# Head mixing of the image attention in two row halves of the array, with uneven sets of taps and the exponential's bias on ScalarE

### What is the reference?

```python
q = _conv1x1(x, wq, bq).reshape(Bq, NUM_HEAD, DIM_K, N).transpose(0, 1, 3, 2)
k = _conv1x1(x, wk, bk).reshape(Bq, NUM_HEAD, DIM_K, N)
...
att = jnp.einsum('bhnd,bhdm->bhnm', q, k) * SCALE
att = jnp.einsum('bhnm,gh->bgnm', att, w_th1) + b_th1[None, :, None, None]
att = jax.nn.softmax(att, axis=-1)
att = jnp.einsum('bhnm,gh->bgnm', att, w_th2) + b_th2[None, :, None, None]
net = jnp.einsum('bhnm,bhmd->bhnd', att, v)
net = net.transpose(0, 1, 3, 2).reshape(Bq, DH, Hq, Wq)
return _conv1x1(jax.nn.relu(net), w_proj, b_proj)
```

### Which lines change?

The 128 partitions of a block are reordered from (head, 16 queries) to (half, head, 8 queries). Mixing a tile of keys becomes two matmuls, one for each half of the array's rows, with 64 contracted rows, 128 weight columns and 64 streamed columns each, into two PSUM buffers of eight tiles; the copies write eight queries at a stride. ScalarE adds the bias that VectorE added. The head table is multiplied out once at the start, and the floor of the factor is taken off without the clamp at zero. The sets of taps of image 0 go 3, 1, 1, 3 to the blocks of a half pair. Image 1 has three mixing buffers.

```diff
     HEADS, QB, GQ = 8, 16, 64
     NJ = GQ // QB
     NPAIR = N // GQ // 2
     CH = 1024
     NCH = N // CH
-    MB = 4
-    NMB = N // PT // MB
-    MIXB = 2
+    ROWS = 2
+    QR = QB // ROWS
+    RP = P // ROWS
+    MB = N // PT // NCH
+    NUNIT = NCH * ROWS
+    MIXB = 2 if side else 3
     KEYT = N // PT
...
-        p_mix = r.ps("p_mix", [P, MIXB, MB, P])
+        p_mix = r.ps("p_mix", [P, MIXB, MB, HEADS, QR])
...
+            SETS_OF = ((0, 1, 2), (3,), (4,), (5, 6, 7))
...
-            def mix(n, j, m, unguarded):
-
-                if m % 2 == 0:
-                    pe.wait_ge(exp_done, NCH * n + m // 2 + 1)
+            def mix(n, j, c, unguarded):
+
+                pe.wait_ge(exp_done, NCH * n + c + 1)
+                free = NUNIT * n + ROWS * (c + 1) - MIXB if c else NUNIT * n
                 if not unguarded:
-                    pe.wait_ge(mix_copied, NMB * n + m - MIXB + 1)
+                    pe.wait_ge(mix_copied, free)
                 for t in range(MB):
-                    keys = (m * MB + t) * PT
-                    last = nc.tensor.matmul(p_mix[:, m % MIXB, t, :], prob[:, j % 2, keys:keys + PT],
-                                            mixw[:, j % 2, keys // CH, :, :].rearrange("p h q -> p (h q)"),
-                                            start=True, stop=True)
-                last.then_inc(mix_done, 1)
+                    keys = c * CH + t * PT
+                    for rg in range(ROWS):
+                        rows = slice(rg * RP, rg * RP + RP)
+                        last = nc.tensor.matmul(p_mix[:, (ROWS * c + rg) % MIXB, t, :, :].rearrange("p h q -> p (h q)"),
+                                                prob[rows, j % 2, keys:keys + PT],
+                                                mixw[rows, j % 2, c, :, :].rearrange("p h q -> p (h q)"),
+                                                start=True, stop=True, tile_position=(rg * RP, 0))
+                        if t == MB - 1:
+                            last.then_inc(mix_done, 1)
...
             def exps(n, parity, c):
 
+                act.wait_ge(chunk_top, NCH * n + c + 1)
+                nc.scalar.activation(bias[:, parity, c:c + 1], ntop[:, parity, c:c + 1], ACT.Identity,
+                                     bias=b1s[:, 0:1]).then_inc(bias_ready, 1)
                 act.wait_ge(bias_ready, NCH * n + c + 1)
                 nc.scalar.activation(prob[:, parity, c * CH:(c + 1) * CH], p_s[:, c % 2, :], ACT.Exp,
                                      bias=bias[:, parity, c:c + 1], accum_out=zs[:, parity, c:c + 1]).then_inc(exp_done, 1)
...
-            def copy_mix(n, m, j):
-
-                act.wait_ge(mix_done, NMB * n + m + 1)
-                nc.scalar.activation(att[:, j, m * MB:(m + 1) * MB, :, :].rearrange("p t h q -> p (t h q)"),
-                                     p_mix[:, m % MIXB, :, :].rearrange("p t k -> p (t k)"), ACT.Copy).then_inc(mix_copied, 1)
+            def copy_mix(n, u, j):
+
+                act.wait_ge(mix_done, NUNIT * n + u + 1)
+                c, rg = divmod(u, ROWS)
+                nc.scalar.activation(att[:, j, c * MB:(c + 1) * MB, :, rg * QR:(rg + 1) * QR],
+                                     p_mix[:, u % MIXB, :, :, :], ACT.Copy).then_inc(mix_copied, 1)
...
-                step.link(nc.vector.tensor_reduce(ntop[:, parity, c:c + 1], p_s[:, c % 2, :], AX.X, ALU.max, negate=True))
-                nc.vector.tensor_tensor(bias[:, parity, c:c + 1], ntop[:, parity, c:c + 1], b1s[:, 0:1],
-                                        ALU.add).then_inc(bias_ready, 1)
-
-            def row_top(parity, step):
-
+                nc.vector.tensor_reduce(ntop[:, parity, c:c + 1], p_s[:, c % 2, :], AX.X, ALU.max,
+                                        negate=True).then_inc(chunk_top, 1)
...
-                step.link(nc.vector.tensor_scalar(fac[:, :], fac[:, :], PROB_FLOOR, 0.0, ALU.subtract, ALU.max))
                 step.link(nc.vector.tensor_tensor(z[:, :], fac[:, :], zs[:, parity, :], ALU.mult))
                 step.link(nc.vector.tensor_reduce(zt[:, :], z[:, :], AX.X, ALU.add))
                 step.link(nc.vector.reciprocal(zt[:, :], zt[:, :]))
-                step.link(nc.vector.scalar_tensor_tensor(wz[:, :, :], fac[:, :].unsqueeze(2).to_broadcast([P, NCH, HEADS]),
-                                                         zt[:, 0:1], w2[:, :].unsqueeze(1).to_broadcast([P, NCH, HEADS]),
-                                                         ALU.mult, ALU.mult))
-                shape = [P, NCH, HEADS, QB]
-                nc.vector.tensor_tensor(mixw[:, parity, :, :, :], own_query[:, :, :].unsqueeze(1).to_broadcast(shape),
-                                        wz[:, :, :].unsqueeze(3).to_broadcast(shape), ALU.mult).then_inc(mixw_ready, 1)
+                step.link(nc.vector.tensor_scalar(share[:, :], fac[:, :], PROB_FLOOR, zt[:, 0:1], ALU.subtract, ALU.mult))
+                table = head_w[:, :, :].rearrange("p h q -> p (h q)").unsqueeze(1).to_broadcast([P, NCH, RP])
+                nc.vector.tensor_tensor(mixw[:, parity, :, :, :].rearrange("p c h q -> p c (h q)"), table,
+                                        share[:, :].unsqueeze(2).to_broadcast([P, NCH, RP]), ALU.mult).then_inc(mixw_ready, 1)
...
+            step.link(nc.vector.tensor_tensor(head_w[:, :, :], own_query[:, :, :],
+                                              w2[:, :].unsqueeze(2).to_broadcast([P, HEADS, QR]), ALU.mult))
...
-                        a = 2 * (half * NJ + j)
+                        sets = [8 * half + k for k in SETS_OF[j]] if side else []
                         top(n + 1, (j + 1) % 2, 2, step)
                         if side:
-                            weigh(i, a, step)
-                            join_corners(a, step)
+                            weigh(i, sets[0], step)
+                            join_corners(sets[0], step)
                         top(n + 1, (j + 1) % 2, 3, step)
-                        row_top((j + 1) % 2, step)
+                        row_top(n + 1, (j + 1) % 2, step)
                         if j == 0:
                             dve.wait_ge(q_loaded, 16 * grp + 16)
                         queries(qg[:, j * QB:(j + 1) * QB], (j + 1) % 2, step)
                         if side:
-                            sum_taps(i, a, step)
+                            sum_taps(i, sets[0], step)
                         if j == 1 and not first:
                             rectify(grp - 1, step)
-                        if side:
-                            weigh(i, a + 1, step)
+                        if side and len(sets) > 1:
+                            weigh(i, sets[1], step)
+                            join_corners(sets[1], step)
                         top(n + 2, j % 2, 0, step)
                         weights(n + 1, (j + 1) % 2, step)
-                        if side:
-                            join_corners(a + 1, step)
-                            sum_taps(i, a + 1, step)
+                        if side and len(sets) > 1:
+                            sum_taps(i, sets[1], step)
+                            weigh(i, sets[2], step)
+                            join_corners(sets[2], step)
                         top(n + 2, j % 2, 1, step)
+                        if side and len(sets) > 1:
+                            sum_taps(i, sets[2], step)
...
-    f["l2_bth1"] = np.repeat(o["b_th1"], 16).reshape(P, 1)
-    f["l2_th2"] = np.repeat(o["w_th2"].T, 16, axis=0)
-    f["l2_delta"] = np.tile(np.eye(16, dtype=np.float32)[None, :, None, :], (8, 1, 8, 1)).reshape(P, 8, 16)
+    f["l2_bth1"] = np.tile(np.repeat(o["b_th1"], 8), 2).reshape(P, 1)
+    f["l2_th2"] = np.tile(np.repeat(o["w_th2"].T, 8, axis=0), (2, 1))
+    f["l2_delta"] = np.tile(np.eye(8, dtype=np.float32)[None, :, None, :], (16, 1, 8, 1)).reshape(P, 8, 8)
```

More of the change, by code:

```diff
@@ L1056, in attention @@
         q0 = r.sb("q0", [P, 3 * QB])
-        qt = r.sb("qt", [P, HEADS, QB])
-        qt_h = r.sb("qt_h", [P, 2, HEADS, QB], F16)
-        qt_l = r.sb("qt_l", [P, 2, HEADS, QB], F16)
+        qt = r.sb("qt", [P, ROWS, HEADS, QR])
+        qt_h = r.sb("qt_h", [P, 2, ROWS, HEADS, QR], F16)
+        qt_l = r.sb("qt_l", [P, 2, ROWS, HEADS, QR], F16)
         w1 = r.sb("w1", [P, HEADS])
@@ L1062, in attention @@
         b1s = r.sb("b1s", [P, 1])
-        own_query = r.sb("own_query", [P, HEADS, QB])
+        own_query = r.sb("own_query", [P, HEADS, QR])
         w2 = r.sb("w2", [P, HEADS])
-        wz = r.sb("wz", [P, NCH, HEADS])
-        mixw = r.sb("mixw", [P, 2, NCH, HEADS, QB])
+        head_w = r.sb("head_w", [P, HEADS, QR])
+        share = r.sb("share", [P, NCH])
+        mixw = r.sb("mixw", [P, 2, NCH, HEADS, QR])
         wp = r.sb("wp", [P, 4, P])
@@ L1085, in attention @@
         q_loaded, q_used, x_loaded, stored = r.sem("q_loaded"), r.sem("q_used"), r.sem("x_loaded"), r.sem("stored")
-        qt_ready, s_done, bias_ready, exp_done = (r.sem(n) for n in ("qt_ready", "s_done", "bias_ready", "exp_done"))
```

(35 more changed lines are left out.)

### What does the profiler show before the change?

How to read it: one execution, slowest core, us unless ns; L and a number is a source line. 1 busy time by engine, 2 the same in 40 slices (tenths; PEclk the granted TensorE clock), 3 DMA queues, 4 the chain that set the end, 5 groups by cost and what they waited for, 6 DMA issues and landing times. The chain is left out here.

```text
span 17402.5 us, 328700 instructions
## 1 busy us (share of the span) xinstructions
PE 12215.3 (70%) x123156; PEld 8679.4 (50%) x123156; DVE 10625.9 (61%) x18618; ACT 5074.4 (29%) x9372; POOL 7572.8 (44%) x7580
## 2 busy tenths in 40 slices
PE   2323231644455228889888888886999999999987
PEld 1000000311111105777777777774588888888866
DVE  3666666566666643887877877785244444444444
ACT  0000000000000002444444444442255555555542
POOL 3777777677777732555555555552000000000000
PEclk8666665877777659999999999998999999999999
DMA  5334333433333332333333333333100000000010
GB/s 151 103 103 124 103 103 103 128 105 105 109 103 104 105 96 87 81 82 81 81 82 79 81 81 81 82 80 89 55 3 3 3 3 3 3 3 3 3 31 21
DMA packets 654345, 1238.62 MB, mean 71 GB/s; under 512 B 334002, under 2 KB 373810, under 8 KB 649196
## 3 DMA queue, kind: packets, MB, share of 16 engines
q0 software_dynamic: 360960, 994.30, 20.5%
q1 hardware_dynamic: 244480, 206.85, 4.0%
q10 hardware_dynamic: 47488, 17.32, 0.4%
HBM read 1135.97 MB, written 117.63 MB: 72 GB/s over the span
## 5 line engine op out<-in xcount | busy, mean ns | idle before, releaser
L1429 DVE TENSOR_REDUCE at_ntop<-at_p_s 128x1 f32<-128x1024 f32 x2060 | 2521.4, 1224 | 2919.3 <-PE at_p_s L1235 2811.1
L1249 PE MATMUL at_p_mix<-at_mixw,at_prob 128*128 128x128 f32 x32768 | 4140.0, 280 | 0.0
L1249 PEld LDWEIGHTS at_p_mix<-at_mixw,at_prob 128*128 128x128 f32 x32768 | 3997.3, 195 | 247.1 <-issue 17.6
L1378 ACT ACTIVATE at_att<-at_p_mix 128x512 f32<-128x512 f32 x4096 | 2412.8, 596 | 3966.2 <-PE at_p_mix L1249 3966.1
L1193 POOL DMA_INDIRECT at_G<-tab_b,at_idx x2368 | 2592.2, 1095 | 721.7 <-issue 721.7
L453 POOL DMA_INDIRECT db_G<-tab_b,db_idx x2368 | 2361.2, 997 | 779.2 <-issue 721.0
L1235 PE MATMUL at_p_s<-at_ksb,at_qt_h 128*128 128x512 f16 x8240 | 2182.1, 388 | 578.7 <-ACT at_prob L1367 522.9
L1367 ACT ACTIVATE at_prob<-at_p_s,at_bias 128x1024 f32<-128x1024 f32 x2060 | 2285.7, 1110 | 968.5 <-DVE at_bias L1430 968.1
L453 POOL DMA_INDIRECT da_G<-tab_a,da_idx x2176 | 2193.1, 1008 | 703.8 <-issue 663.4
L1275 PEld LDWEIGHTS at_p_net<-at_att,at_vsb 128*64 128x64 f32 x65536 | 2008.7, 140 | 322.4 <-issue 322.3
L1275 PE MATMUL at_p_net<-at_att,at_vsb 128*64 128x64 f32 x65536 | 2114.3, 225 | 0.0
(11 more groups left out here) (245 smaller groups left out, 12137.4 us busy)
## 6 DMA issues: line engine op xcount, KB each, us to landing
at_tapw<-in_l_tap_b POOLq DMA_DIRECT2D x320, 160.0 KB
db_G<-tab_b,db_idx POOLq DMA_INDIRECT x2368, 2.8
at_G<-tab_b,at_idx POOLq DMA_INDIRECT x2368
da_G<-tab_a,da_idx POOLq DMA_INDIRECT x2176, 2.8
at_tapw<-in_l_tap_b POOLq DMA_DIRECT2D x192, 128.0 KB
tab_b<-fimg SPq DMA_DIRECT2D x16, 1089.0 KB
xh<-gn_xout SPq DMA_DIRECT2D x8, 2048.0 KB, 6.3
v<-qkv_vs SPq DMA_DIRECT2D x16, 1024.0 KB, 4.6
```

The lines of the kernel that those rows point to most:

```text
L1249: last = nc.tensor.matmul(p_mix[:, m % MIXB, t, :], prob[:, j % 2, keys:keys + PT], mixw[:, j % 2, keys // CH, :, :].rearrange("p h q -> p ...
L1378: nc.scalar.activation(att[:, j, m * MB:(m + 1) * MB, :, :].rearrange("p t h q -> p (t h q)"), p_mix[:, m % MIXB, :, :].rearrange("p t k - ...
L1429: step.link(nc.vector.tensor_reduce(ntop[:, parity, c:c + 1], p_s[:, c % 2, :], AX.X, ALU.max, negate=True))
```

### How long did it take before?

| | busy us | share of the span |
|---|---|---|
| TensorE matmuls | 12215.3 | 70% |
| TensorE weight loads (overlap the matmuls) | 8679.4 | 50% |
| VectorE | 10625.9 | 61% |
| ScalarE | 5074.4 | 29% |
| GpSimd | 7572.8 | 44% |

### What happened to the run time?

Run time went up by 2.6%.

The changed kernel took 17831.12 us (median of 4 runs, 17819.84 to 17879.74), the kernel before 17391.96 us (4 runs, 17380.62 to 17399.43): ratio 1.0258, 95% interval 1.0239 to 1.0278. It is 2.6% slower. The profiled execution has a span of 17833.5 us.

What follows compares the result with a forecast made beforehand. TensorE was taken to set the pace in both attentions, its mixing bound by weight loads after the change. 17396 us plus 660 for partition changes less 530 back in image 0 gave about 17530 us, range 16750 to 18000.

Steps and rivals of the forecast that it cites:

- loads and not streamed columns would bound the halves: Mixing in both attentions: 32 loads a slot, two side by side, need 1.7 us, so halving the streamed columns gains nothing.
- the return in image 0: Image 0's attention: VectorE's lighter blocks and uneven sets of taps cut TensorE's waits and lowered clock, giving back 530 us.
- The price of changing the array's partition: Before and after each mixing: 0.2 us a switch, 26 more a group, 330 us in each image, 660 us added.
- TensorE never waits in image 1: Image 1's attention: TensorE sets the pace without waiting, a slot's mixing taking 1.79 us.
- the two terms: Both attentions: 660 us added by partition changes in the two images, 530 us given back in image 0.
- The strongest counter-case: Mixing: loads of 64 rows are cheap or hidden, mixing nears 0.9 us a slot, time near 16500 us; faster overall 0.38.

### Why was the prediction off in size?

The forecast was slower, 17530 us, 134 us above the kernel before; the kernel took 17831, 439 us or 2.6% above it. The direction was right and the time lies inside the range of 16750 to 18000, but the difference was forecast at under a third.

**The main cause.** Mixing in two halves of the rows costs 534 us: with the rest of the change alone the kernel took 17297 us, with the row halves 17831. Nothing is won on TensorE, because the load of 128 weight columns sets the pace of mixing: a pair of loads into the two halves starts every 112 ns, as one full load did, and there are as many pairs as there were loads. With 32 streamed columns instead of 64 the pairs kept their 112 ns and the plain slot its length (3.31 us, 3.33 with 64); with 64 weight columns instead of 128 in seven of eight tiles the narrow pairs came every 58 ns and the slot fell to 2.73 us. What is added is time where the array goes over from full matmuls to halves and back. That loads and not streamed columns would bound the halves, so that nothing is gained, was predicted, and was right. One reading in it was wrong: it took the 112 ns of the kernel before for the rate of 128 streamed columns and a load for 105 ns. The 105 come from eight loads of the projection in 0.84 us up to the first load of the next score, which starts only 0.06 us behind the last; among themselves they start 112 ns apart, with 64 streamed columns. So the load alone accounts for the pace before the change too; whether 128 streamed columns alone would need as long, no run shows. The Trainium skill ("TensorE: Matmul & The Clock Gate", section "LDWEIGHTS (loading the stationary operand)") states that a load's time goes by its columns and not by the contraction's rows. The records agree: 193 ns with 64 rows, 195 with 128.

**The step that failed is the return in image 0.** It was put at 530 us, from TensorE's 395 us of waiting for the exponential and the lowered clock, as if less work on VectorE and another dealing out of the sets of taps would take nearly all of that away. Without row halves the rest of the change gave 94 us; with the sets left even besides, 84. The prediction's own count sets a limit that it did not use: 1.3 us of VectorE's work in each of 256 blocks are 333 us, and the remaining 200 would have had to come from the uneven sets. Measured, the lighter blocks took 211 us off VectorE in image 0 and made image 0 109 us shorter; TensorE's wait for the exponential stayed (452 us before, 456 after), VectorE's own wait for scores grew from 584 to 703 us, and the time at the lower clock fell from 484 to 308 us. Dealing the sets 3, 1, 1, 3 to the blocks instead of 2, 2, 2, 2 gave nothing (17831 us uneven, 17826 even; 17297 and 17308 without row halves): it took TensorE's wait to 377 us, but put VectorE before patches that were not there yet, 373 us of waits where there had been 66 with even sets.

Why the waits stay is in part open. In the timeline a maximum that ScalarE and TensorE need stands behind a set of taps of some 2.4 to 2.8 us, and the score after next behind its exponential; this is an argument for the order of the work. But in the blocks without values VectorE also had more to do than TensorE (16.1 us a block against 12.3 us for four plain slots), and it waited for scores elsewhere, at the loop's end and around the values. No run moved a maximum or had the patches ready earlier, so order and amount were not told apart.

**The price of changing the array's partition was counted too high.** It was put at 0.2 us a change and 26 changes a group, 5 us a group and 330 us an image. Its estimate came from a slot with weighted values, 3.14 us longer than a plain one, of which 48 pairs of half-width loads at 52 ns were to explain 2.5; such pairs start every 58 ns in the trace, which makes it 2.8 and leaves under 0.2 us a change. The plain slot with its two changes grew by 0.25 us, and the 30 slots of a pair of groups without the loop's end by 6.0 us: 3.0 us a group, 190 us in image 1. These 0.25 us vanish without the row halves (3.08 us), and they lie at the mixing's two ends, not in its pitch: 0.09 us between score and mixing, 0.15 from the first mixing matmul to the next score. The Trainium skill ("TensorEngine Tiling (Array Packing)", section "Key Properties") says that changing the tiling mode drains TensorE. The places of the added time agree with that; no run tried the change of partition by itself.

**The loop's end was missed.** The prediction had it that TensorE never waits in image 1. In the kernel before it stood idle 2.0 us where its loop jumps back, once a pair, and in the kernel after this passage grew by 5.7 us a pair, some 180 us in all. The wait became 6.1 us, in two parts, the second of 2.7 us behind the loop's first weight load, and 1.2 GHz was granted for 10.2 us around it (3.4 before). With 16 idle matmuls ahead of the loop, which shift it in memory, the second part was gone, the last slot of a pair fell from 12.55 to 9.29 us and the kernel to 17709 us. So 3.3 of the 5.7 us are from the place of the code and no property of mixing; of the other 2.4 us, 1.6 are a slot that still begins at the lower clock. The Trainium skill ("Runtime: NRT & Kernel Launch", section "Instruction fetch mechanics") says that instructions come in blocks of 16 KiB and that a taken branch out of the fetched ones stalls. The records agree in that: the instruction queue moved 17.09 MB in 1043 packets, 16384 bytes each, and the branch's own record lasts 3.7 us before and 4.3 after. That the second part is such a fetch is inferred from the shift, since the profile names no partner. In image 0 this passage did not grow (last slot 8.86 and 8.98 us).

So the two terms were 660 and 530 us where the runs show 534 and 94: the cost 126 us too high, the return 436 too high. That the cost came so near is in part luck: in image 1, 359 us against 330, an overcounted change of partition stood for a loop's end that had not been seen; in image 0 the row halves cost 180 us against 330. There TensorE's waits and its lower clock changed with them (waits for the exponential 241 us, 377 without row halves; lower clock 915 us, 524 without), and the two were not told apart. The strongest counter-case, cheap loads of 64 rows and 16500 us, is excluded by the 112 ns from pair to pair.

### What carries over to other kernels?

Splitting a matmul over row halves halves the streamed columns but not the weight columns of each load. Here loads of 128 weight columns came every 112 ns with 128, 64 and 32 streamed columns, so nothing was to be had; the narrower weight paid. Before splitting, look for a matmul of the same weight width with fewer streamed columns in the trace, and take the distance from start to start within its group, not up to another group's first record.

An engine's idle time behind a busy partner is not the sum to expect from a lighter partner. The work taken off the partner is the first limit (here 211 us off, 109 us back); the partner's own waits in the same stretch show how much of it can be lost again.

### What did the runs show of the hardware?

- Full f32 weight loads of 128 columns come 112 ns apart at 2.4 GHz, with 128 streamed columns and with 64 alike.
- Such loads into the two row halves run side by side: a pair every 112 ns, with 64 streamed columns and with 32; with 64 weight columns a pair every 58 ns.
- Going over from full matmuls to ones in row halves and back costs 0.25 us in a plain slot of 3.08 us, of it 0.09 before the mixing and 0.15 from its first matmul on.
- The cost of a loop's jump on TensorE depends on where its head lies in memory: shifted by 16 matmuls the same body's idle time ahead of the first score fell from 6.13 to 2.72 us.
- With fewer streamed columns and the same loads, one run spent 1612 us of image 0 at 1.2 GHz, against 915 us.
